# GpSimd's indexed transfers in a routed feed-forward: planned TensorE slots to wait for, and small powers between scatter blocks

### Which function is being tuned?

```python
def _moe_forward(hidden_states, router_weight, e_bias, gate_w, up_w, down_w, sh_gate_w, sh_up_w, sh_down_w):
    x = hidden_states.reshape(-1, H)                      # (4096, 256)
    tidx, tw = _route(x, router_weight, e_bias)           # 4 experts of 16, and their weights
    g = jnp.einsum('th,eih->tei', x, gate_w)
    u = jnp.einsum('th,eih->tei', x, up_w)
    h = jax.nn.silu(g) * u
    yo = jnp.einsum('tei,ehi->teh', h, down_w)
    combine = jnp.zeros((T, E), tw.dtype).at[jnp.arange(T)[:, None], tidx].add(tw)
    routed = jnp.einsum('te,teh->th', combine, yo)
    shared = _mlp(hidden_states.reshape(-1, H), sh_gate_w, sh_up_w, sh_down_w)
    return (routed + shared).reshape(orig_shape)

x = x + 0.5 * _L0_ffn_ref(_layernorm(x, axis=-1), ...)
x = x + _L0_attn_ref(_layernorm(x, axis=-1), ...)
x = x + 0.5 * _L0_ffn_ref(_layernorm(x, axis=-1), ...)
```

### Which lines change?

`rest` becomes a 128x1 power, taken not between the transfers of a block but ahead of a scatter block: of every second block in the first group, of every block but the first in the other two (5, 11 and 7 powers in a feed-forward). Nothing stands between transfers of a gather any more. Ahead of every second transfer of all scatters, and of the gathers of the first two groups, GpSimd waits until TensorE has finished a planned number of slots, which grows by 3 for every 8 transfers.

```diff
-RESTS = 6 * NB
+BURST = 2
+REST_SCATTER = (2, 1, 1)
...
-    idle = sb("idle", [P, RESTS])
+    idle = sb("idle", [P, 2 * NB])
...
         def rest():
 
-            G.memset(idle[:, rests[0]:rests[0] + 1], 0.0)
+            G.tensor_tensor(idle[:, rests[0]:rests[0] + 1], ones_m[:, 0:1], half_neg[:, 0:1], ALU.pow)
             rests[0] += 1
 
+        def keep_behind(slots, n):
+            if n % BURST == 0 and slots + 3 * n // 8 > 0:
+                pool.wait_ge(slot_done, slots + 3 * n // 8)
+
         def scatter(g, b):
+            if b and b % REST_SCATTER[g] == 0:
+                rest()
             for k in range(4):
+                keep_behind(2 if fresh else 1, 4 * (SUB * TILE0[g] + b) + k)
                 G.indirect_dma_start(xg[0:USED[g] * P, :], bass.IndirectOffsetOnAxis(ap=rows[g][:, b, k:k + 1], axis=0),
                                      xn[:, SUB * TILE0[g] + b, :], None, bounds_check=USED[g] * P - 1,
                                      oob_is_err=False).then_inc(scattered[g], 16)
-                if k < 3:
-                    rest()
...
                 for k in range(4):
+                    if g < NG - 1:
+                        keep_behind(SLOTS.combine(g, 0) - COMBINE, 4 * b + k)
                     G.indirect_dma_start(gbuf[:, n % GBUF, k, :], None, yg[0:USED[g] * P, :],
                                          bass.IndirectOffsetOnAxis(ap=rows[g][:, b, k:k + 1], axis=0),
                                          bounds_check=USED[g] * P - 1,
                                          oob_is_err=False).then_inc(gathered[n % GBUF], 16)
-                    if k < 3:
-                        rest()
```

### What did one profiled run look like?

One profiled execution on the slowest core, in us unless ns is written; L12 is line 12 of the kernel. 1 busy time (PEld: TensorE's weight loads), 2 busy tenths in 40 slices (PEclk: granted clock), 3 DMA queues, 4 the chain that ended last, 5 costly groups with the idle time before them and its releaser, 6 DMA issues.

```text
span 1433.0 us, 23386 instructions
## 1 busy us (share of the span) xinstructions
PE 1281.9 (89%) x6904; PEld 1105.3 (77%) x6904; DVE 894.6 (62%) x2190; ACT 626.6 (44%) x1088; POOL 972.6 (68%) x1340
## 2 busy tenths in 40 slices
PE   5797999999997699999999999897888999999990
PEld 5596888888885578888888888786776888888870
DVE  5766632254659987878878787776647622354553
ACT  2144334434334456566665665563242324444320
POOL 3578881384868497887979788731784882484866
PEclk9798999999998799999999999998998999999995
DMA  9974575587763201000000100111724575687653
GB/s 354 407 287 169 186 263 195 194 272 242 244 230 131 92 2 32 28 31 16 31 16 30 44 1 30 53 60 43 281 100 163 190 253 200 206 278 240 225 166 113
DMA packets 86919, 218.43 MB, mean 152 GB/s; under 512 B 16272, under 2 KB 28560, under 8 KB 85904
## 3 DMA queue, kind: packets, MB, share of 16 engines
q1 hardware_dynamic: 62224, 149.82, 29.1%
q0 software_dynamic: 24576, 67.14, 14.7%
HBM read 109.43 MB, written 107.48 MB: 151 GB/s over the span
## 4 chain that ended last, share of the span: by engine, by line
PE 52%; DVE 17%; POOL 12%; issue 11%; DMA 4%; ACT 3%; POOLq 0%; DVEq 0%; SPq 0%; ACTq 0%; another core or an unknown queue 0%
PE ps L1088 10%; PE ps L1122 8%; POOL f_gbuf L500 6%; PE ps L1093 6%; PE ps L1056 4%; PE ps L2060 4%; PE ps L2062 4%; PE ps L2061 4%; DVE at_xs L1860 4%; PE ps L2121 3%; POOL xg L474 3%; PE ps L1072 2%; PE ps L2122 1%; DMA f_gbuf<-yg,f_rows 1%; PE ps L2110 1%
## 5 line engine op out<-in xcount | busy, mean ns | idle before, releaser
L500 POOL DMA_INDIRECT f_gbuf<-yg,f_rows x256 | 269.2, 1051 | 188.3 <-DMA yg<-f_yo 134.4
L474 POOL DMA_INDIRECT xg<-f_xn,f_rows x256 | 251.8, 984 | 114.2 <-DVE f_rows L776 60.2
L1088 PE MATMUL ps<-f_wgu,f_xT 128*128 x1248 | 299.0, 383 | 2.0 <-DVE f_hT L829 2.0
L1088 PEld LDWEIGHTS ps<-f_wgu,f_xT 128*128 128x128 f32 x1248 | 227.7, 193 | 27.4 <-issue 2.3
L825 DVE TENSOR_TENSOR f_h<-ps,f_sg 128x256 f32<-128x256 f32 x156 | 66.0, 423 | 233.9 <-ACT f_sg L553 233.2
L553 ACT ACTIVATE f_sg<-ps 128x256 f32<-128x256 f32 x156 | 59.9, 384 | 326.2 <-PE ps L1088 326.2
L849 DVE SCALAR_TENSOR_TENSOR f_xin<-f_gbuf,f_w,f_xin 128x256 f32<-128x256 f32 x256 | 128.5, 502 | 74.5 <-DMA f_gbuf<-yg,f_rows 67.4
L1122 PE MATMUL ps<-f_wd,f_hT 128*128 x624 | 161.7, 382 | 9.6 <-DVE f_hT L833 9.5
L1093 PE MATMUL ps<-f_xT,f_wgu_sh 128*128 128x256 f32 x512 | 132.0, 412 | 22.1 <-DVE f_hT L829 22.1
L1122 PEld LDWEIGHTS ps<-f_wd,f_hT 128*128 128x128 f32 x624 | 117.1, 190 | 30.1 <-issue 14.7
L540 ACT COPY f_xT<-ps 128x512 f32<-128x512 f32 x212 | 123.0, 580 | 38.8 <-PE ps L1056 21.1
(11 more groups left out here) (258 smaller groups left out, 2719.5 us busy)
## 6 DMA issues: line engine op xcount, KB each, us to landing
f_xq<-xg SPq DMA_DIRECT2D x78, 512.0 KB, 4.5
yg<-f_yo SPq DMA_DIRECT2D x156, 256.0 KB, 3.0
xg<-f_gbuf SPq DMA_DIRECT2D x39, 512.0 KB, 16.4
f_wgu<-in_gate_up SPq DMA_DIRECT2D x4, 1280.0 KB, 15.2
f_xin<-in_x SPq DMA_DIRECT2D x8, 512.0 KB, 7.1
xg<-f_xn,f_rows POOLq DMA_INDIRECT x256
f_gbuf<-yg,f_rows POOLq DMA_INDIRECT x256, 3.8
x<-f_xin SPq DMA_DIRECT2D x8, 512.0 KB, 4.2
```

The costliest lines, as they stand in the source:

```text
L474: G.indirect_dma_start(xg[0:USED[g] * P, :], bass.IndirectOffsetOnAxis(ap=rows[g][:, b, k:k + 1], axis=0), xn[:, SUB * TILE0[g] + b, :], N ...
L500: G.indirect_dma_start(gbuf[:, n % GBUF, k, :], None, yg[0:USED[g] * P, :], bass.IndirectOffsetOnAxis(ap=rows[g][:, b, k:k + 1], axis=0), ...
L1088: last = T.matmul(gu_ps[:, j % 2, s * 2 * P:(s + 1) * 2 * P], x_of(k, s, d), weight(wgu[:, :, d, :], experts[s]), start=(d == 0), stop=(d ...
```

### How fast was the old version?

| | |
|---|---|
| time, median of 3 runs | 1434.47 us (1433.75 to 1434.99) |
| the profiled execution's own time | 1434.85 us |
| its span | 1433.0 us |
| TensorE busy | 1281.9 us, 89% |
| VectorE busy | 894.6 us, 62% |
| ScalarE busy | 626.6 us, 44% |
| GpSimd busy | 972.6 us, 68% |
| indexed scatters on GpSimd | 256, 251.8 us busy |
| indexed gathers on GpSimd | 256, 269.2 us busy |
| mean granted TensorE clock | 0.951 of full |

### Faster or slower?

About level: a run takes 0.45% more time than it did.

The changed kernel takes 1440.73 us, median of 15 runs (1437.73 to 1443.89). In the same comparison the kernel before takes 1434.47 us (15 runs, 1429.71 to 1440.34). The ratio is 1.0045, with a 95% interval of 1.0031 to 1.0058. That is about 6.3 us slower. The profiled execution took 1439.95 us, with a span of 1438.2 us and a mean granted TensorE clock of 0.956.

A forecast was written before the change was run, and what follows sets the result against it. The prediction took TensorE to bound both feed-forwards, except where it runs out of scattered rows and GpSimd's pace passes to the end. 5.1 + 5.1 + 0.9 = 11 us, plus 1 to 2 us of clock, gave 1446.5 us, range 1438 to 1453 us.

The forecast's parts named there:

- removing the constants brings nothing: Scatters and gathers: removal should bring almost nothing, as a transfer starts every 1.28 us with or without a constant between.
- The feared way to a faster kernel: Bare transfers follow 0.2 us closer: 7 us won in each second group, 5 us in the last gather; about 1428 us.
- the planned waits hardly bind: Waits for TensorE's slots: the plan asks 1.22 us a transfer, below the 1.28 us that GpSimd needs.
- One detail: Second feed-forward's very first scatter: should wait about 3 us for slot 1, swallowed before the second group's stop.
- the price of a power: GpSimd at a scatter block boundary: the gap grows from 0.30 to 0.76 us, by 0.46 us a power.
- the term of the first feed-forward: First feed-forward: 5.1 us from the second group's 11 powers, about 0.9 us more from the first group's five.
- The lost clock: Behind TensorE's stops, grown to 7 or 8 us: 1 to 2 us added for a lower granted clock.
- The sum: Both feed-forwards: 5.1 + 5.1 + 0.9 = 11 us slower, before 1 to 2 us of lower clock.

### Why the prediction had the right direction and too large a size

**The main cause.** The change is slower because of 11 small powers: those that stand between the 12 scatter blocks of the second feed-forward's second group. Each takes about 0.58 us on GpSimd, and stretches the scatters by 0.54 us in the rows looked at, 0.52 us on average. The group's scatters went from 60.48 to 66.25 us from first to last, 5.8 us more. The read of the group's first quad waits for the last of them, and TensorE waits for that read: its stop went from 2.61 to 7.40 us. With these 11 powers alone the kernel took 1443.27 us against 1433.87 us (ratio 1.0057, 1.0037 to 1.0077); what that median has beyond the 5.8 us of scatters and about 1 us of clock is not explained, but its interval begins at 5.3 us. Without any power, everything else as changed, it took 1433.99 us (ratio 1.0002, 0.9988 to 1.0017).

**Right: removing the constants brings nothing.** The prediction read from the profile that two transfers are 0.31 us apart with a constant between them and 0.30 us across a block boundary without one. With nothing between any transfers, the scatters still started 1.28 us apart. The feared way to a faster kernel, transfers that close up once nothing stands between them, did not happen.

**Right: the planned waits hardly bind.** With the waits taken out and the powers kept, the ratio was 1.0050 (1.0032 to 1.0068), beside 1.0045 with them. In the changed kernel's profile 5.4 us of GpSimd's idle time before scatters is put down to TensorE, in 17 pieces. All but one are the gaps of 0.18 to 0.30 us that stand there without a wait too; the one that is longer, 1.18 us at 73.00 us, lies in the first feed-forward's first group. One detail was wrong: the second feed-forward's first scatter did not wait 3 us for a slot. It waited for VectorE's row numbers as before, and started 0.38 us after TensorE began the matmuls there (0.39 us before).

**Nearly right: the price of a power.** The prediction had 0.46 us, from another power of the same shape and the gaps around. The rows show 0.54 us, mostly because the transfer right behind a power also took 1.04 us in place of 0.97 us. Eleven of them made 5.8 us, not 5.1 us.

**Wrong: the term of the first feed-forward.** The prediction took 5.1 + 0.9 us for it, by this reasoning: TensorE stops there for the second group's first quad, the quad waits for the group's scatters, so every microsecond of the scatters passes to the end. The middle step failed. TensorE did stop, for 1.65 us, but the read had been held up by its place in SyncE's order, behind a store of products that waited for ScalarE, and not by the scatters. The last scatter had been issued at 180.46 us. In the profiles in which such a scatter ends the wait, SyncE moves on 2.4 to 4.0 us after its issue, so the rows were there at 183 to 184.5 us, and the read went out at 191.14 us. That leaves 6.7 to 8.3 us of slack. With the powers in the first feed-forward only, the last scatter came 5.8 us later, the read came at 190.22 us, and the kernel took 1435.1 us against 1433.87 us (ratio 1.0010, 0.9996 to 1.0025). With three powers at each boundary of that group, the last scatter came 16.5 us later, the read 8.3 us later, and the kernel took 1444.21 us against 1434.89 us (ratio 1.0072, 1.0048 to 1.0097). So the slack is used up first, and what goes beyond it costs in full.

In the profile of the changed kernel the last scatter of this group comes 8.8 us later and the read 1.55 us later, but 3 us of the 8.8 are not due to powers. GpSimd waited 1.18 us for a slot at 73.00 us and 2.53 us for VectorE's `f_var` at 77.78 us. With the same code in this feed-forward, the kernel with powers there only had 0.30 and 0.27 us at these places. SyncE's stores were later by 1.34 us too, so the scatter added about 0.2 us at most. By the start of the second feed-forward's first scatter, the changed kernel was 0.76 us behind (1007.12 to 1007.88 us), and the one without any power 1.67 us (1008.79 us). No loss from the powers of the first feed-forward can be told from the spread between executions.

**The lost clock.** The prediction added 1 to 2 us for a lower granted clock behind the longer stops. The rows of the second feed-forward bear out about 1 us for its one stop: TensorE took up the quad 5.94 us later (1156.94 to 1162.88 us), but the first gather, which waits for TensorE's products, started 7.06 us later (1233.23 to 1240.29 us). Here are the first two stretches of 10 us from where TensorE took up the quad (stretch, length, busy (x) of TensorE, its weight loads, VectorE, ScalarE and GpSimd, granted clock, DMA share, GB/s), first before:

```profile
1156.94:1166.94 10.00, 10.00 (x45) 8.74 (x46) 0.85 (x2) 2.70 (x6) 8.24 (x15) 0.84 0.83 296
1166.94:1176.94 10.00, 10.00 (x56) 8.87 (x55) 2.87 (x7) 3.07 (x8) 8.24 (x15) 1.00 0.67 225
```

and after:

```profile
1162.88:1172.88 10.00, 10.00 (x42) 8.58 (x42) 0.85 (x2) 2.70 (x6) 7.84 (x9) 0.76 0.71 258
1172.88:1182.88 10.00, 10.00 (x56) 8.87 (x55) 2.80 (x6) 2.58 (x6) 8.13 (x9) 1.00 0.68 238
```

The granted clock was 1.00 in the 10 us ahead of either stop (from 1144.33 us before, from 1145.48 us after). Behind the stop of 2.61 us it was 0.84 over 10 us, behind the stop of 7.40 us 0.76; both are means of the two levels, 1.2 and 2.4 GHz, and 10 us later both kernels were back at 1.00. So the short stop had already cost some clock, and the long one cost only 0.08 of 10 us more. That is 0.8 us at the full clock, an estimate from these rows, out of the 1.1 us. The Trainium skill, "TensorE: Matmul & The Clock Gate", section "What's actually happening", says that the clock has just these two states and falls back to the lower one when the engine idles. The trace agrees with the fall, from 1.00 ahead of the stop to 0.76 behind it.

**The sum, corrected.** These are the differences between the two profiled executions, all in the second feed-forward. The second group's first scatter started 0.8 us later. The scatters added 5.8 us. From the last scatter's issue to the quad's first matmul 0.6 us came back (6.99 to 6.39 us). The stretch up to the first gather added 1.1 us, most of it clock. From there to the last group's first gather 1.6 us came back (5.48 us later, 1383.68 to 1389.16 us): TensorE's idle time there fell from 3.00 to 1.57 us, in stops for VectorE, and why these were shorter is not known. At the end the span is 5.2 us longer, beside 6.3 us between the medians. The prediction had 12: it counted the scatters of two feed-forwards and 0.9 us more, where those of one reached the end. The forecast range of 1438 to 1453 us held the 1440.73 us because it was wide; half of the sum rested on a path that does not carry it.

### What carries over to other kernels?

A stop of an engine "for a transfer" names the transfer, not what held the transfer back. Before passing a producer's delay on to the end, compare when the producer finished with when the transfer was issued: if the two are no further apart than a landed transfer takes, 2 to 3 us in the second feed-forward here, the delay passes in full, and if they are 11 us apart, as in the first, something else, here the issuing queue's order, holds it and there is slack. The slack is finite: add to the delay and the producer ends last after all. Two stages with the same code and the same stop can differ in this, so read each one.

### What did the runs show of the hardware that was not expected?

Indexed transfers issued by GpSimd mostly start every 1.28 us (scatter, 0.97 us busy) or 1.31 us (gather, 1.00 us busy), whether a small constant, a semaphore wait that is already met, or nothing stands between them: up to 0.12 us of GpSimd work between two of them is free. A 128x1 power is not: the first costs 0.54 us, three in a row 1.59 us. The first transfer behind a power is longer by 0.07 us.

From the issue of a group's last scatter to the issue of the read that waits for it took 2.99 us before and 2.44 us after in the second feed-forward, and 2.43 us in the first with three powers. The Trainium skill, "DMA: Bandwidth & Descriptors", section "Anatomy of one DMA — SWDGE (gpsimd) path", puts the fixed cost of one transfer at about 2.0 us, most of it the confirmation of the write. The measured 2.4 to 3.0 us, which hold the 1 us of GpSimd's own work too, do not contradict it. In the first feed-forward, with powers there only, the trace puts 3.97 us between the two (186.23 to 190.22 us), and part of that may be SyncE's own order.
